# Start of a fused audio-tower kernel: the input asked for in portions behind the small parameters, one VectorE sum in the fold of beta into b1, three steps moved in the fill

**Trace summary.** One profiled execution on the slowest core, in us unless ns is written; L12 is line 12 of the kernel. 1 busy time (PEld: TensorE's weight loads), 2 busy tenths in 40 slices (PEclk: granted clock), 3 DMA queues, 4 the chain that ended last, 5 costly groups with the idle time before them and its releaser, 6 DMA issues.

```text
span 151.4 us, 2588 instructions
## 1 busy us (share of the span) xinstructions
PE 133.8 (88%) x668; PEld 78.9 (52%) x669; DVE 108.7 (72%) x544; ACT 96.0 (63%) x185; POOL 53.8 (36%) x61
## 2 busy tenths in 40 slices
PE   6729997896769997998999899989989899999793
PEld 2127844462636475457546645854564446454353
DVE  3234558999787548787987888798577897857381
ACT  3001034724695899799889979988995668753600
POOL 5000207832122020572266048226402660623660
PEclk9985589999999999999999999999999999999998
DMA  3899300000000830038007402910646600291922
GB/s 64 236 260 400 127 0 2 0 0 4 0 0 4 204 78 4 0 83 198 35 7 195 121 0 55 229 37 11 174 108 157 155 0 6 61 234 30 252 60 69
DMA packets 9022, 13.85 MB, mean 92 GB/s; under 512 B 944, under 2 KB 3376, under 8 KB 9008
## 3 DMA queue, kind: packets, MB, share of 16 engines
q1 hardware_dynamic: 8144, 12.66, 32.4%
q10 hardware_dynamic: 864, 1.03, 2.8%
HBM read 12.50 MB, written 1.18 MB: 90 GB/s over the span
## 4 chain that ended last, share of the span: by engine, by line
PE 73%; ACT 10%; issue 8%; DVE 6%; ACTq 1%; DMA 1%
PE expert L947 18%; PE hidden L933 12%; PE hidden L934 9%; ACT L477 4%; ACT g_sb L477 4%; PE turned L891 4%; PE mixed L1018 3%; PE turned L994 3%; PE scores L986 3%; PE expert L918 2%; PE turned L959 2%; PE expert L902 2%; PE expert L912 2%; PE mixed L1006 1%; PE scores L947 1%
## 5 line engine op out<-in xcount | busy, mean ns | idle before, releaser
L477 ACT ACTIVATE g_sb<-hidden,b_f 128x512 f32<-128x512 f32 x64 | 40.8, 683 | 13.7 <-PE hidden L934 10.9
L933 PE MATMUL hidden<-x2t,w_hi 128*128 128x512 f32 x64 | 29.5, 460 | 5.6 <-ACT g_sb L477 5.6
L947 PE MATMUL expert<-g_sb,w_b 128*64 128x512 f32 x120 | 29.7, 607 | 0.6 <-ACT g_sb L477 0.5
L934 PE MATMUL hidden<-x2t,w_lo 128*128 128x512 f32 x64 | 25.3, 395 | 0.0
L718 DVE SCALAR_TENSOR_TENSOR yw<-expert,w_b,w_bc 128x512 f32<-128x512 f32 x30 | 21.8, 741 | 3.4 <-PE expert L947 3.1
L337 POOL TENSOR_TENSOR rstd<-ve,minus_half 128x4 f32<-128x4 f32 x8 | 8.1, 1012 | 38.5 <-DVE ve L657 38.5
L333 POOL TENSOR_TENSOR rstd<-ve,minus_half 128x4 f32<-128x4 f32 x8 | 8.1, 1014 | 36.3 <-DVE ve L609 36.3
L933 PEld LDWEIGHTS hidden<-x2t,w_hi 128*128 128x128 f32 x64 | 12.1, 189 | 14.9 <-issue 13.5
L361 POOL TENSOR_TENSOR y<-yw 128x512 f32<-128x512 f32 x8 | 10.3, 1286 | 13.9 <-DVE yw L718 7.3
L947 PEld LDWEIGHTS expert<-g_sb,w_b 128*64 128x64 f32 x120 | 7.1, 135 | 12.7 <-issue 7.5
L934 PEld LDWEIGHTS hidden<-x2t,w_lo 128*128 128x128 f32 x64 | 12.1, 189 | 1.0 <-issue 0.2
(11 more groups left out here) (152 smaller groups left out, 233.7 us busy)
## 6 DMA issues: line engine op xcount, KB each, us to landing
w_bc<-w_dram SPq DMA_DIRECT2D x30, 256.0 KB, 4.5
x_sb<-in_x SPq DMA_DIRECT2D x3, 768.0 KB, 13.8
out<-h_all SPq DMA_DIRECT2D x7, 128.0 KB, 1.9
x_sb<-in_x SPq DMA_DIRECT2D x2, 384.0 KB, 8.6
w_bc<-w_dram ACTq DMA_DIRECT2D x2, 256.0 KB, 5.4
w_cols_sb<-in_w_cols SPq DMA_DIRECT2D x1, 260.0 KB, 12.6
w_b<-in_w SPq DMA_DIRECT2D x1, 258.0 KB, 12.1
w_sb<-in_w ACTq DMA_DIRECT2D x1, 256.0 KB, 11.6
```

The source lines that it names most:

```text
L477: nc.scalar.activation(g_sb[r % 2][e][:], hidden[e % 2][:], ACT.Gelu, bias=b1_f[:, e:e + 1]).then_inc(g_ready, 1)
L933: MM(hidden[e % 2][:], w1_hi[:, e], x2t[r % 2][:], start=True, stop=False)
L934: MM(hidden[e % 2][:], w1_lo[:, e], x2t[r % 2][:], start=False, stop=True).then_inc(hidden_done, 1)
L947: last = MM(pair_bank(d, q)[half * C:(half + 1) * C], w2_sb[:, 2 * q + half], g_sb[d % 2][2 * q + half][:], start=True, stop=True)
```

**Old kernel.**

| | before |
|---|---|
| time, median of 3 runs | 152.9 us (152.03 to 153.7) |
| profiled execution, its own time | 153.16 us |
| its span | 151.4 us |
| TensorE busy | 133.8 us, 88% |
| VectorE busy | 108.7 us, 72% |
| ScalarE busy | 96.0 us, 63% |
| GpSimd busy | 53.8 us, 36% |
| chain that ended last | PE 73%, ACT 10%, issue 8%, DVE 6% |

**Computes.**

```python
x = max_pool_same(x, 2, 1)
x = conv1d_depthwise(x, blur_kernel)            # 3 taps, SAME
h = max_pool_same(x, 2, 2)                      # (32, 128, 64)

n = layernorm(h)
Q, K, V = n @ Wq + bq, n @ Wk + bk, n @ Wv + bv
h = h + softmax(causal(Q @ K.T / 8)) @ V

n = layernorm(h) * gamma + beta
top_vals, top_idx = top_k(n @ Wr + br, 2)
w = softmax(top_vals)
for e in range(8):
    h_e = gelu(n @ W1[e] + b1[e])               # 64 -> 128
    y = y + (h_e @ W2[e] + b2[e]) * w_full[..., e, None]
h = h + y
```

**Modification.**

1. Only group 0 of x is asked for at the start. SyncE waits for the rows, then asks for group 1; waits for the attention parameters, then asks for group 2, w1 (so far on ScalarE's queue), groups 3 and 4, w1_cols and w2.
2. The fold of beta into b1 was one product and seven additions on GpSimd; now GpSimd does the product, after the second power step of tile 0, and VectorE does one reduction and one addition, ahead of the ranking of tile 0.
3. In the fill, ScalarE's tanh of tile 0 goes behind the first two GELUs; VectorE's steps around it change places; on TensorE the turn of the probabilities and the attention of tile 0 each go ahead of one blur product.

```diff
--- before.py
+++ after.py
@@ -86,7 +86,8 @@
         w1_sb = sb("w1_sb", [P, E // 2 * H])
 
         w1_cols_sb = sb("w1_cols_sb", [P, E * C + E])
-        b1_part = [sb(f"b1_part{i}", [P, E, C >> i]) for i in range(7)]
+        b1_part = sb("b1_part", [P, E, C])
+        b1_sum = sb("b1_sum", [P, E])
         w1_hi = sb("w1_hi", [P, E, H], F32R)
         w1_lo = sb("w1_lo", [P, E, H], F32R)
         b1_f = sb("b1_f", [P, E])
@@ -160,7 +161,8 @@
         blur_ready = sem("blur_ready")
         bqk_ready = sem("bqk_ready")
         wqk_t_ready = sem("wqk_t_ready")
-        b1_step = sem("b1_step")
+        b1_part_ready = sem("b1_part_ready")
+        b1_sum_ready = sem("b1_sum_ready")
         b1_ready = sem("b1_ready")
         centre_ready = sem("centre_ready")
         attn_w_centred = sem("attn_w_centred")
@@ -279,8 +281,15 @@
                                 ap=[[2 * BATCH * C, P], [BATCH * C, 3], [1, (hi - lo) * C]])
                 sp.dma_start(x_sb[:, :, lo:hi].rearrange("t r b c -> t r (b c)"), three).then_inc(x_in[g], 16)
 
-            for g in range(len(GROUPS)):
-                load_group(g)
+            load_group(0)
+
+            sp.wait_ge(rows_in, 16)
+            load_group(1)
+            sp.wait_ge(attn_in, 16)
+            load_group(2)
+            sp.dma_start(w1_sb[:], w1).then_inc(w1_in, 16)
+            load_group(3)
+            load_group(4)
             sp.dma_start(w1_cols_sb[:], w1_cols).then_inc(w1_cols_in, 16)
             sp.dma_start(w2_b2[:], w2).then_inc(w2_in, 16)
 
@@ -340,21 +349,13 @@
             def fold_b1():
                 pool.wait_ge(rows_in, 16)
                 pool.wait_ge(w1_cols_in, 16)
-                nc.gpsimd.tensor_tensor(b1_part[0][:], w1_cols_sb[:, 0:E * C].rearrange("p (e c) -> p e c", e=E),
-                                        beta_rows.unsqueeze(1).to_broadcast([P, E, C]), ALU.mult).then_inc(b1_step, 1)
-                for i in range(6):
-                    pool.wait_ge(b1_step, i + 1)
-                    own = C >> (i + 1)
-                    nc.gpsimd.tensor_tensor(b1_part[i + 1][:], b1_part[i][:, :, 0:own], b1_part[i][:, :, own:2 * own],
-                                            ALU.add).then_inc(b1_step, 1)
-                pool.wait_ge(b1_step, 7)
-                nc.gpsimd.tensor_tensor(b1_f[:], b1_part[6][:].rearrange("p e c -> p (e c)"), w1_cols_sb[:, E * C:E * C + E],
-                                        ALU.add).then_inc(b1_ready, 1)
+                nc.gpsimd.tensor_tensor(b1_part[:], w1_cols_sb[:, 0:E * C].rearrange("p (e c) -> p e c", e=E),
+                                        beta_rows.unsqueeze(1).to_broadcast([P, E, C]), ALU.mult).then_inc(b1_part_ready, 1)
 
             turn_spread_1(0)
             turn_spread_1(1)
+            turn_spread_2(0)
             fold_b1()
-            turn_spread_2(0)
 
             def add_first(d):
                 pool.wait_ge(yw_ready, PAIRS * d + 2)
@@ -407,7 +408,6 @@
             act.dma_start(attn_sb[:], attn).then_inc(attn_in, 16)
             act.wait_ge(zeroed, 6)
             nc.scalar.activation(exp_warm[:], minus_half[:, 0:1], ACT.Exp)
-            act.dma_start(w1_sb[:], w1).then_inc(w1_in, 16)
 
             def copy_even(g):
                 lo, hi = GROUPS[g]
@@ -513,9 +513,9 @@
             exps(1)
             take_x2(0)
             take_probs(1)
-            share_gap(0)
             gelu(0, 0)
             gelu(0, 1)
+            share_gap(0)
             scale_1(2)
             gelu(0, 2)
             take_x1(2)
@@ -823,13 +823,17 @@
             moments_1(2)
             variance_1(2)
             take_even(3)
+            dve.wait_ge(b1_part_ready, 1)
+            V.tensor_reduce(b1_sum[:], b1_part[:], AX.X, ALU.add).then_inc(b1_sum_ready, 1)
+            dve.wait_ge(b1_sum_ready, 1)
+            V.tensor_tensor(b1_f[:], b1_sum[:], w1_cols_sb[:, E * C:E * C + E], ALU.add).then_inc(b1_ready, 1)
+            shift_1(2)
             rank(0)
-            shift_1(2)
             choose(0)
             residual(1)
             moments_2(1)
+            pool_z(3)
             weigh(0)
-            pool_z(3)
             scale_2(1)
             take_w(0)
             take_v(2)
@@ -1121,10 +1125,10 @@
             score(0)
             blur_even(2)
             turn_x1(1)
+            turn_probs(0)
             blur_odd_first(2)
-            turn_probs(0)
+            attend(0)
             blur_odd_rest(2)
-            attend(0)
             project(1)
             blur_even(3)
             score(1)
```

**Effect.** Run time went down by 4.8%.

The kernel after takes 144.57 us (median of 4 runs, 144.32 to 145.13); the kernel before took 152.47 us beside it (median of 4, 150.74 to 153.7). The ratio is 0.9523, interval 0.9431 to 0.9615: 7.9 us off by the medians. The profiled execution took 144.32 us with a span of 142.4 us, against 153.16 and 151.4 us before: 9.0 us by the spans. The kernel before spreads widely, and the spread goes with its granted clock: of 13 of its runs taken beside two of the experiments, the 8 with a mean of 0.973 to 0.976 took 151.1 to 151.8 us (spans 149.2 to 150.0) and the 5 with 0.951 to 0.960 took 153.6 to 154.4 us. The profile of before has 0.962 and a span of 151.4, so it is a case in which the low clock lasted long: against those 8 runs 1.4 to 2.2 us of the 9.0 fall away.

The account below looks back on a forecast made before the run. The prediction took the kernel's start as the bound, with TensorE idle 3.90 us until the attention parameters land. Its terms, 3.6 + 0.6 + 0.3 + 1.8 = 6.3 us off 152.9, gave 146.6 us, range 143.5 to 149.8.

Parts of the forecast that it names:

- tanh and fold: In the fill: first GELU about 1.0 us sooner, VectorE's reduction costs about 0.8 us, partly in a wait; net gain 0.6 us.
- the moved turn and attention: In the fill, on TensorE: the moved turn of the probabilities and attention of tile 0 give about 0.3 us.
- The idle time ahead of the attention parameters goes: At the start: small loads down about 5 to 6 us, inside the warm-up products; 3.90 us idle go, counted as 3.6.
- The clock: Blur of the first two groups may run at 2.4 not 1.2 GHz, slightly likelier than not; 2 to 3 us, counted 1.8.
- Group 1 and w1 land in time: Start loads: asked for at about 5 to 6 us, landing by 10 and 15 us; w1's product wanted at about 16 us.
- The way to a slower kernel: w1, behind two groups of x, holds up TensorE's in-order queue past 22 us: 154.5 us; slower by over 1% 0.03.
- The fill: Up to the first GELU: 0.6 us net from tanh and fold, about 0.3 us from the moved turn and attention.
- The tile loop keeps the gain: After the fill: the tile loop follows unchanged, so the gain of 6.3 us should stay.

**Why the prediction was right, and which terms were mis-sized.**

The forecast was 146.6 us, from 3.6 us of TensorE's idle time, 0.6 us for tanh and fold, 0.3 us for the moved turn and attention, and 1.8 us for the clock, all in the fill, with the tile loop unchanged. The measured time is 144.57 us, inside the range of 143.5 to 149.8.

**The main cause.** Nearly the whole gain comes from the order of the loads: with it alone in the kernel before, the profiled span fell from 151.4 to 143.0 us, and the whole change reaches 142.4; the fold of b1 and the moved steps alone made 0.6% (150.13 us beside 151.42). The order of the loads acts in two ways. The attention parameters, 102 KB, land 4.8 us after their issue instead of 9.1, so TensorE's first product of them starts at 6.09 us instead of 10.39: 4.30 us. And since TensorE is idle for 0.53 us there and not for 3.90, the blurs behind run at a granted clock of 1.00 (2.4 GHz) and not of 0.50 (1.2 GHz): the stretch from that product to the product of w1 takes 6.52 instead of 10.17 us in the two profiles: 3.65 us. With the loads left as they were and 33 warm-up products instead of 12, which closed the idle stretch, the clock stayed at 1.00, that stretch took 5.51 us and the span was 147.6: the clock works by itself, without any earlier load.

Only the profiles make the two ways about equal. The one of the kernel before had a mean granted clock of 0.962, while 8 of 13 of its other runs had 0.973 to 0.976 and spans of 149.2 to 150.0 us instead of 151.4. If everything but the clock was the same in them, the clock was worth some 1.5 to 2.2 us there; this is an estimate (3.65 less 1.4 to 2.2), as no trace of such a run was kept.

**The idle time ahead of the attention parameters goes.** Right, and somewhat low: 4.30 us for 3.6. The loads came down as far as forecast (the rows at about 5.4, the parameters at 6.0 us), but the parameters not inside the warm-up products: these ended at 5.56 us this time and not at 6.49, so 0.53 us of idle time were left. The Trainium skill, page "DMA: Bandwidth & Descriptors", section "Issuing engines are not separate DMA queues", says that DMAs started by different engines run on the same 16 DMA engines and interleave. The traces agree: the small loads stood on ScalarE's queue in both kernels, and got faster when SyncE asked for less.

**The clock.** The mechanism was right. 1.8 us were counted, being 2 to 3 us taken at somewhat better than even odds. Against the profile that the forecast was worked out from, 3.65 came, and this is the term that was mis-sized; against the commoner runs of the kernel before, the estimate above has about what was counted, so that this term hit there by its discount for the odds. The worth of the full clock by itself was put too low: the two blurs and the small products between them were nearly all on the path, and in the profiles that stretch differs by 4.66 us at the two clocks (10.17 against 5.51). Of those the kernel after keeps 3.65; about 1.0 us go to loads and VectorE, which now bind: TensorE waits 0.41 us for the first pooled pairs and 0.58 us for w1. The Trainium skill, page "TensorE: Matmul & The Clock Gate", section "Part 1: The HAM clock gate (the "warmup" mystery)", says that the default state is throttled and that activity releases the throttle. The traces agree: the first warm-up products start 0.43 us apart in every kernel here that runs them, and in the kernel after the last ones 0.22 us apart. In the profile of before all twelve kept the slow pace, so whether the clock had risen at all before the idle stretch cannot be seen there. But their pace is not what made the next products slow. In the kernel after with the tanh put back they too started 0.43 us apart up to the last (at 5.86 us), no idle time followed, and the first products of the parameters took 269 to 312 ns each, where they took 417 to 443 ns before.

**Group 1 and w1 land in time.** Nearly: group 1 was pooled at 9.10 us for a forecast of 10; w1, asked for at 6.42 us, landed at 12.56 us, ahead of the forecast 15, but TensorE was ready 0.58 us sooner, since the clock had brought it there. The way to a slower kernel, w1 holding up the queue past 22 us, did not come; its beginning did, in those 0.58 us, and the chain of waits of the kernel after runs through w1's landing.

**The fill.** 0.9 us were forecast (0.6 and 0.3), 1.29 measured, from the w1 product to the first GELU (20.86 to 19.57 us). The move of the tanh gives 1.25 us, not 1.0: with it alone put back the first GELU came 1.25 us later. The sum of b1 on VectorE takes 0.68 us and its addition 0.17, about the 0.8 that was forecast. A gain that the forecast did not see pays for it: the fold's GpSimd product had held up a small VectorE operation ahead of the blur of group 2 (1.00 us instead of 0.15). But the new order of loads removes that collision with the old fold too: with it alone the stretch already took 20.01 us. On top of the loads, fold and moved steps bring 0.44 us in this stretch, and without the move of the tanh they lose 0.81 us (20.82 us). That the moved turn and attention give 0.3 us is not shown, as no run has them alone.

**The tile loop keeps the gain.** Right: from the first GELU to the end it is 109.98 us before and 110.22 after.

**Why spans say 9.0 us and medians 7.9.** The low clock lasts differently long from run to run in the kernel before (151.1 to 154.4 us in 13 runs, the ones with the lower granted clock being the longer), and the one profiled had much of it.

**What to carry to other kernels.**

Ask at the start for what the first products need, and let the bulk wait for its landing on a semaphore: a load of 102 KB came 4.3 us earlier when 3 MB were not asked for beside it. Do not price an idle stretch of TensorE by its length alone: here one of 3.90 us also put the products behind it at half clock, which cost another 3.65 us in the profiled run and an estimated 1.5 to 2.2 us in most others; look at the granted clock and the distance between products right behind it, and at the granted clock of the other runs before a single profile is taken as the usual case. And look again at a change that gains alone once another one stands beside it: the collision that the new fold removed was gone with the new loads anyway. A table load in front of a waited-for operation should stand behind only what it must: a tanh ahead of it cost 1.25 us.

**What the runs showed that was not expected.**

- With 24 warm-up products TensorE was idle for 2.44 us, and its clock fell about 1 us after it had resumed work (10.88 us, then 0.50 from about 11.9 us). In that run it was back at about 15.3 us; in the kernel before it stayed low from about 10.1 to 20.3 us, under nearly unbroken products.
- The granted clock's row reads 1.00 at the start, also while the products run at the pace of the lower clock: 0.43 us between starts of 128x512 bf16 products (0.22 us later on), and in the kernel without warm-up products 0.86 us between blur products with 1.00 beside them. There the distance between starts has to be read, and a mean granted clock near 1 does not show that a kernel ran at full clock from its start (0.998 in that kernel).
- The twelve warm-up products took 5.30 us in the profile of before and 4.37 in that of after, the same instructions: the pace rose inside them in one execution and not in the other. The Trainium skill, page "TensorE: Matmul & The Clock Gate", section "Part 1: The HAM clock gate (the "warmup" mystery)", says that the number of cold products differs between runs of one kernel; these two traces, of two kernels that open with the same products, are in line with it.
